# Top-2 expert layer: token lists of the first two tiles made ahead of the full lists, and the first tile's rows scaled on ScalarE

### What is the reference?

```python
def _L1_ffn_ref(hidden_states, rn_g, rn_b, router_w, router_b, ln_g, ln_b, w1, b1, w2, b2):
    normed = _layernorm(hidden_states, rn_g, rn_b)
    logits = (jnp.einsum('bld,ed->ble', normed, router_w) + router_b).astype(jnp.float32)
    top_w, top_idx = jax.lax.top_k(logits, K)
    top_w = jax.nn.softmax(top_w, axis=-1).astype(hidden_states.dtype)
    onehot = jax.nn.one_hot(top_idx, E, dtype=top_w.dtype)
    combine = jnp.einsum('blke,blk->ble', onehot, top_w)
    out = jnp.zeros_like(hidden_states)
    for e in range(E):
        h = _layernorm(hidden_states, ln_g[e], ln_b[e])
        h = jax.nn.gelu(jnp.einsum('bld,di->bli', h, w1[e]) + b1[e], approximate=False)
        h = jnp.einsum('bli,id->bld', h, w2[e]) + b2[e]
        out = out + combine[..., e:e + 1] * h
    return out
```

### What does the change do?

Two lists of two tiles each are made first from narrow columns (`soon`), with the same place marks, and GpSimd gathers tiles 0 and 1 by them; the other gathers wait for the full lists as before. The full lists' products come after, with GpSimd's part of their columns now made by VectorE. The lane table moves to the end of VectorE's routing work, the products of ones around the lists become fewer, and ScalarE scales tile 0's rows instead of VectorE.

```diff
+                def scale_first():
+
+                    e.wait_ge(s_t, 1)
+                    e.wait_ge(s_in[0], columns_landed(0))
+                    for k in range(2):
+                        m = e.activation(rT[:, 0, k, :], T[0][:, P * k:P * k + P], ACT.Identity, bias=col[:, 0, NJ + 2 + k:NJ + 3 + k],
+                                         scale=col[:, 0, NJ + k:NJ + k + 1])
+                    m.then_inc(s_te, 1)
+
                 head.scalar(e)
+                scale_first()
                 for n in range(tiles):
                     r, i = n % 2, entry_of(n)
                     if mixed_tile(n) is None:
 
                 e.memset(gate[:], 0.0).then_inc(s_z, 1)
                 head.vector(e)
-                evac(0)
...
                                          compute_op=ALU.add).then_inc(s_os[n % YR], 16)
 
                 head.pool(e)
-                for n in range(AHEAD):
+                for n in range(SOON):
+                    fetch(n)
+                head.listed(e)
+                for n in range(SOON, AHEAD):
                     fetch(n)
                 head.stored(e)
...
+def list_tokens(c, e, tokens, lists, n, f, ii, s):
+
+    part, tile = (lists[:, n * i:n * i + n] for i in (1, 2))
+    c(e.tensor_copy(f, part))
+    c(e.scalar_tensor_tensor(f, tile, float(P), f, ALU.mult, ALU.add))
+    c(e.tensor_copy(ii, f))
+    skip = n - tokens.shape[1]
+    e.tensor_scalar(tokens, ii[:, skip:], TOK - 1, None, ALU.bitwise_and).then_inc(s, 1)
+
+
+def list_table(c, e, table, lists, n, f, ii, s_tab, first=0):
+
+    used = lists[:, 0:n]
+    list_tokens(c, e, table[:, first:, 0], lists, n, f[:, 0, :], ii, s_tab)
     c(e.scalar_tensor_tensor(f[:, 1, :], used, -float(SKIP), f[:, 0, :], ALU.mult, ALU.add))
     e.tensor_scalar(table[:, :, 1], f[:, 1, :], float(SKIP), None, ALU.add).then_inc(s_tab, 1)
...
                 e.wait_ge(s_by, 1)
                 e.tensor_tensor(cb[:], cs[:], t8[:, 2, :].unsqueeze(1).to_broadcast(sh), ALU.add).then_inc(s_by, 1)
                 for k in range(2):
-                    e.wait_ge(s_rt, k + 1)
-                    list_scaled(e, rhs[k], None, ttile[k][:], s_sd[1])
+                    e.wait_ge(s_rs, k + 1)
+                    list_scaled(e, soon[k], None, ttile[k][:], s_ss[1])
                 e.wait_ge(K["s_kept"], 32 * (NT // GT))
+                e.wait_ge(s_st, 1)
+
+            def listed(e):
                 e.wait_ge(s_tab, 1)
 
...
-                keep_clock(e, F, K, 40)
+                keep_clock(e, F, K, 36)
                 for k in range(2):
-                    if k == 1:
-                        keep_clock(e, F, K, 2)
+                    for q in range(2):
+                        e.wait_ge(s_ss[q], k + 1)
+                    i = list_eight(e, F[:, 0:3 * SOON], ohp[k], soon[k], k == 0, k == 1, s_oh, NT // PG * k, lambda: None)
+                i.then_inc(s_cn, 1)
+                keep_clock(e, C, K, 4)
+                for k in range(2):
                     for q in range(2):
                         e.wait_ge(s_sd[q], k + 1)
-                    i = list_eight(e, L[:, 256:256 + 3 * SLOTS], ohp[k], rhs[k], k == 0, k == 1, s_oh, NT // PG * k,
-                                   lambda: keep_clock(e, F, K, 2))
+                    i = list_eight(e, L[:, 256:256 + 3 * SLOTS], ohp[k], rhs[k], k == 0, k == 1, s_oh, NT // PG * k, lambda: None)
                 i.then_inc(s_cn, 1)
-                keep_clock(e, F, K, 10)
                 e.wait_ge(s_od, AT_GATES)
                 e.transpose(G[0:2 * NT, 0:P], gcat[:].rearrange("p o t -> p (o t)"), K["identf"][:]).then_inc(s_gc, 1)
-                keep_clock(e, F, K, 12)
+                keep_clock(e, F, K, 2)
 
             def route_scalar(e):
                 before.scalar(e)
                 e.wait_ge(s_cn, 2)
                 e.activation(cs[:], Cv, ACT.Copy).then_inc(s_by, 1)
                 e.wait_ge(s_io, N_IO)
+                for k in range(2):
+                    e.wait_ge(s_rs, k + 1)
+                    list_scaled(e, soon[k], part, None, s_ss[0])
                 for k in range(2):
                     e.wait_ge(s_rt, k + 1)
...
+
+                def places(dst, n, k, s):
+                    shape = [P, NT, n]
+                    e.tensor_tensor(dst[:, :, 0, :], stl[:, k, :].unsqueeze(2).to_broadcast(shape),
+                                    slots[:, 0:n].unsqueeze(1).to_broadcast(shape), ALU.is_equal).then_inc(s, 1)
+
+                def tile_column(k):
+                    e.wait_ge(s_rt, k + 1)
+                    list_scaled(e, rhs[k], None, ttile[k][:], s_sd[1])
                 for k in range(2):
-                    e.tensor_tensor(rhs[k][:, :, 0, :], stl[:, k, :].unsqueeze(2).to_broadcast(sh2),
-                                    slots[:].unsqueeze(1).to_broadcast(sh2), ALU.is_equal).then_inc(s_rt, 1)
+                    places(soon[k], SOON, k, s_rs)
                 for k in range(2):
                     mark_eight(e, ohp[k], spos[:, k, :], place[:], s_oh)
-
-                c(e.tensor_tensor(lg1[:], lf1[:], lend[:, 0:E1 - 1].unsqueeze(1).to_broadcast([P, NL, E1 - 1]), ALU.is_ge))
-                c(e.tensor_reduce(ls[:, 0, :], lg1[:], axis=AX.X, op=ALU.add))
-                c(e.tensor_tensor(ls[:, 1, LANES:NL], ls[:, 0, LANES:NL], ls[:, 0, 0:NL - LANES], ALU.not_equal))
-                c(e.scalar_tensor_tensor(ls[:, 1, :], lf1[:, :, 0], lend[:, E1 - 1:E1], ls[:, 1, :], ALU.is_lt, ALU.mult))
-                e.tensor_copy(ltab[:], ls[:]).then_inc(s_et, 1)
+                places(rhs[0], SLOTS, 0, s_rt)
                 e.wait_ge(s_cn, 3)
-                list_table(c, e, table, L[:, 256:256 + 3 * SLOTS], SLOTS, lf, li[:], s_tab)
-                e.wait_ge(s_tab, 2)
-                e.tensor_scalar(table[:, :, 2], table[:, :, 1], SKIP + TOK - 1, None, ALU.bitwise_and).then_inc(s_tab, 1)
-                e.tensor_scalar(table2[:], table[:, PAIRS:SLOTS, 1], TOK, None, ALU.bitwise_xor).then_inc(s_tab, 1)
+                list_tokens(c, e, table[:, 0:SOON, 0], F[:, 0:3 * SOON], SOON, lfs[:], lis[:], s_st)
+                tile_column(0)
+                places(rhs[1], SLOTS, 1, s_rt)
+                tile_column(1)
+
                 e.wait_ge(s_ex, 1)
                 c(e.tensor_scalar(pp, ed, 1.0, None, ALU.add))
                 c(e.reciprocal(pp, pp))
                 o(e.tensor_scalar(gcat[:, 0, :], pp, gates[:, 7:8], None, ALU.mult))
                 o(e.tensor_tensor(gcat[:, 1, :], gcat[:, 0, :], ed, ALU.mult))
                 assert o.count == AT_GATES
+                e.wait_ge(s_cn, 4)
+                list_table(c, e, table, L[:, 256:256 + 3 * SLOTS], SLOTS, lf, li[:], s_tab, SOON)
+                e.wait_ge(s_tab, 2)
+                e.tensor_scalar(table[:, :, 2], table[:, :, 1], SKIP + TOK - 1, None, ALU.bitwise_and).then_inc(s_tab, 1)
+                e.tensor_scalar(table2[:], table[:, PAIRS:SLOTS, 1], TOK, None, ALU.bitwise_xor).then_inc(s_tab, 1)
+
+                c(e.tensor_tensor(lg1[:], lf1[:], lend[:, 0:E1 - 1].unsqueeze(1).to_broadcast([P, NL, E1 - 1]), ALU.is_ge))
+                c(e.tensor_reduce(ls[:, 0, :], lg1[:], axis=AX.X, op=ALU.add))
+                c(e.tensor_tensor(ls[:, 1, LANES:NL], ls[:, 0, LANES:NL], ls[:, 0, 0:NL - LANES], ALU.not_equal))
+                c(e.scalar_tensor_tensor(ls[:, 1, :], lf1[:, :, 0], lend[:, E1 - 1:E1], ls[:, 1, :], ALU.is_lt, ALU.mult))
+                e.tensor_copy(ltab[:], ls[:]).then_inc(s_et, 1)
```

More of the change, by code:

```diff
@@ L781 @@
 SKIP = 1 << 16
+SOON = 2
 def clear_rows(e, table, K):
@@ L942, with __init__ @@
 class Head:
-    def __init__(self, sync, tensor, scalar, vector, pool, stored, gates=None, late=None):
+    def __init__(self, sync, tensor, scalar, vector, pool, stored, gates=None, late=None, listed=None):
         self.sync, self.tensor, self.scalar, self.vector, self.pool = sync, tensor, scalar, vector, pool
-        self.stored, self.gates, self.late = stored, gates, late
+        self.stored, self.gates, self.late, self.listed = stored, gates, late, listed
 def tile_banks(nc, ctx, pre):
@@ L2549, in top2_layer @@
         s_od, s_gc, s_gt = sem("d_od"), sem("d_gc"), sem("d_gt")
-        s_sd = [sem("d_scaled_act"), sem("d_scaled_pool")]
+        s_sd = [sem("d_scaled_act"), sem("d_scaled_dve")]
+        s_rs, s_st, s_ss = sem("d_rt_soon"), sem("d_tab_soon"), [sem("d_soon_act"), sem("d_soon_pool")]
         def entry(e, n, k, top):
@@ L2630, in top2_layer @@
             rhs = [sb2(f"rhs{i}", [P, NT, 3, SLOTS], BF16) for i in range(2)]
+            soon = [sb2(f"soon{i}", [P, NT, 3, SOON], BF16) for i in range(2)]
+            lfs, lis = sb2("lfs", [P, SOON]), sb2("lis", [P, SOON], I32)
             lf = sb2("lf", [P, 2, SLOTS])
@@ L2796, in route_vector @@
                 assert o.count == AT_GATES
+                e.wait_ge(s_cn, 4)
[8 more added lines that the diff above has]
+                e.tensor_copy(ltab[:], ls[:]).then_inc(s_et, 1)
             K["w_ready"] = 2
```

(3 more changed lines are left out.)

### What did one profiled run look like?

How to read it: one execution, slowest core, us unless ns; L and a number is a source line. 1 busy time by engine, 2 the same in 40 slices (tenths; PEclk the granted TensorE clock), 3 DMA queues, 4 the chain that set the end, 5 groups by cost and what they waited for, 6 DMA issues and landing times.

```text
span 725.3 us, 16125 instructions
## 1 busy us (share of the span) xinstructions
PE 671.6 (93%) x5116; PEld 538.6 (74%) x5122; DVE 368.1 (51%) x1125; ACT 314.3 (43%) x843; POOL 360.9 (50%) x566
## 2 busy tenths in 40 slices
PE   4889999999999999998999888999999999999995
PEld 2446666666759999996876544899896899789964
DVE  3578888997568454534788777121113121312220
ACT  3456666656453433332587650423232232332321
POOL 6355555543035756343267773645545454555323
PEclk9999999999999999999999999999999999999998
DMA  6986666661939999924144364679995657364521
GB/s 207 192 193 132 135 132 132 133 116 57 336 113 367 378 378 377 327 85 125 31 69 66 65 219 160 193 211 302 314 268 129 168 139 218 68 165 113 123 31 16
DMA packets 153143, 126.58 MB, mean 175 GB/s; under 512 B 51265, under 2 KB 142700, under 8 KB 153066
## 3 DMA queue, kind: packets, MB, share of 16 engines
q1 hardware_dynamic: 143258, 113.02, 55.1%
q0 software_dynamic: 9808, 12.60, 8.3%
HBM read 163.24 MB, written 23.87 MB: 258 GB/s over the span
## 4 chain that ended last, share of the span: by engine, by line
PE 62%; DVE 11%; SPq 7%; DMA 6%; issue 6%; ACT 6%; POOL 1%; ACTq 0%; DVEq 0%; POOLq 0%
PE e_HP L1299 12%; PE e_Y L1337 10%; PE e_HP L1041 8%; PE e_Y L1053 8%; PE O L692 3%; DVE a_nm L540 3%; ACT a_pexp L396 3%; PE S L1948 2%; DMA c_flat<-c_att 2%; SPq L2553 2%; PE e_HP L1948 2%; PE S L658 2%; PE e_Y L1351 1%; PE S L676 1%; PE c_U L2268 1%
## 5 line engine op out<-in xcount | busy, mean ns | idle before, releaser
L1382 ACT ACTIVATE w_down<-e_HP,e_col 128x128 f32<-128x128 f32 x256 | 73.1, 369 | 143.1 <-PE e_HP L1299 137.7
L1299 PEld LDWEIGHTS e_HP<-e_rT,w_up 128*128 128x128 f32 x1024 | 118.6, 192 | 5.3 <-issue 3.0
L1299 PE MATMUL e_HP<-e_rT,w_up 128*128 128x128 f32 x1024 | 120.3, 276 | 1.9 <-issue 1.0
L1480 POOL DMA_INDIRECT out<-e_yo,d_table x38 | 61.1, 1608 | 117.1 <-DVE e_yo L1436 87.6
L1337 PE MATMUL e_Y<-w_down 128*128 128x256 f32 x512 | 115.7, 379 | 0.0
L1337 PEld LDWEIGHTS e_Y<-w_down 128*128 128x128 f32 x512 | 94.9, 190 | 11.8 <-DMA w_down<-L_ffn_w_in 0.2
L1433 DVE TENSOR_TENSOR e_yo<-e_Y,e_b2b 128x256 f32<-128x256 f32 x35 | 14.8, 424 | 161.8 <-PE e_Y L1337 140.4
L540 DVE TENSOR_REDUCE a_nm<-S 128x2 f32<-128x512 f32 x128 | 83.0, 682 | 18.2 <-PE S L660 18.2
L396 ACT ACTIVATE a_pexp<-S 128x1024 f32<-128x1024 f32 x64 | 64.0, 1014 | 23.6 <-PE S L680 19.1
L1086 ACT ACTIVATE e_hT<-e_HP,e_col 128x128 f32<-128x128 f32 x128 | 36.5, 369 | 58.2 <-PE e_HP L1041 55.8
L1041 PEld LDWEIGHTS e_HP<-e_rT,w_up 128*128 128x128 f32 x512 | 59.5, 192 | 2.2 <-DVE e_rT L1099 1.5
(11 more groups left out here) (406 smaller groups left out, 1252.7 us busy)
## 6 DMA issues: line engine op xcount, KB each, us to landing
w_up<-L_ffn_w_in SPq DMA_DIRECT2D x38, 1024.0 KB
w_down<-L_ffn_w_in SPq DMA_DIRECT2D x32, 1024.0 KB
w_up<-L_ffn_W_in SPq DMA_DIRECT2D x16, 1024.0 KB, 9.1
w_down<-L_ffn_W_in SPq DMA_DIRECT2D x16, 1024.0 KB, 11.3
scr<-a_parts SPq DMA_DIRECT2D x48, 128.0 KB
e_b2b<-L_ffn_b_in SPq DMA_DIRECT2D x48, 128.0 KB, 5.7
x_sb<-L_ffn_w_in SPq DMA_DIRECT2D x6, 1024.0 KB
ctx_sb<-L_ffn_w_in SPq DMA_DIRECT2D x6, 1024.0 KB
```

Of the source, the lines that this page charges most:

```text
L1299: m = e.matmul(HP[i % 2][:, j, :], w1[:, s, k, P * j:P * j + P], rT[:, r, k, :], start=(k == 0), stop=(k == 1))
L1382: m = e.activation(hT[:, r, j, :], HP[i % 2][:, j, :], ACT.Gelu, bias=col[:, n % 4, j:j + 1])
L1480: e.indirect_dma_start(outs, at, yo[:, n % YR], None, bounds_check=TOK - 1, oob_is_err=False, compute_op=ALU.add).then_inc(s_os[n % YR], 16)
```

### How long did it take before?

| | us |
|---|---|
| median of 3 runs | 727.37 (727.12 to 727.92) |
| the profiled execution's own time | 727.13 |
| span of the profile | 725.3 |
| TensorE busy | 671.6 (93% of the span) |
| tile places known in the routing stage (end of `d_spos`) | 441.43 |
| 12 products of ones before the first turn of rows | 451.05, for 2.77 |
| first turn of rows (`e_T`) | 453.67, for 0.38 |
| first product with an expert's weights (`e_HP`) | 454.93 |

### Faster or slower?

The edit hardly moved the run time (-0.43%).

The changed kernel took 725.08 us (median of 12 runs, 722.33 to 728.18) against 727.88 us of the kernel before (12 runs, 725.13 to 730.68). The ratio is 0.9957, 95% interval 0.9936 to 0.9978; of 727.88 us that is 3.1 us less, between 1.6 and 4.7. Single runs of either kernel are spread over 5.6 and 5.9 us, so the mechanism is read from the traces and the times only bound it.

The account below looks back on a forecast made before the run. TensorE was taken to set the pace after the first tile, 7.2 us per tile. Tile 0's 1.6 us head start was mostly lost waiting for tile 1's weights, giving 727.0 us, range 725.5 to 728.0.

Parts of the forecast that it names:

- the length of the marks: VectorE's place marks in the routing stage: counted at 4.35 us, ending near 446.2 us instead of 447.1.
- tile 0's first product: TensorE's first product of tile 0: claimed to start some 1.6 us earlier, rows turned near 452.0 instead of 453.67.
- the load of tile 1's weights: Load asked for only after the gates are stored: claimed near 453.6 us, against 453.44 before.
- the gates: Gates' store at the routing stage's end: claimed near 452.0 us instead of 451.55, waiting for the later full lists.
- the time would stay the same: Whole kernel: 727.0 us predicted, with a chance of 0.69 that the time stays within 0.2%.
- the loss at tile 1: Start of tile 1: between 0.4 us earlier and as before, tile 0's 1.6 us turning into a wait for weights.
- The estimate that these weights landed only shortly before they were needed: Tile 1's 1 MB of weights, kernel before: estimated by bytes moved to land only shortly before the product at 459.15 us.

### Why the prediction missed: VectorE's marks were slow only beside GpSimd

All steps are counted in us from the moment at which the routing stage knows the places of all pairs in their tiles. The marks are VectorE's four instructions that make the one-hot columns of these places.

- **The main cause.** The kernel is faster because tile 1's first product, behind which the tiles follow one another, starts 1.79 us earlier (17.72 before, 15.93 with the change; 15.98 in a second execution). The marks took 4.35 us before, because GpSimd multiplied two wide columns beside them; with that work gone from beside them they take 2.59 us. The gates are stored 1.52 us earlier and tile 1's weights asked for 1.76 us earlier. With two products of the old size put back on GpSimd, 1.85 us came back on VectorE, tile 1 started at 17.34 us, and the time was 0.9989 of the kernel before (0.9964 to 1.0013). That kernel still had the early gathers, the scaling on ScalarE and the fewer products of ones: with slow marks all of these together brought tile 1 forward by 0.38 us.
- **The step that failed: the length of the marks.** The prediction carried the 4.35 us over as if they were a property of the instruction, and put the marks' end 4.8 us after the places; it was 2.8. The steps behind them, which it counted on from there, came about 2 us before their forecasts: tile 0's first product at 9.86 us instead of 11.9, and the load of tile 1's weights at 10.25 instead of 12.2. The clue stood in the trace of before: two of the four marks took 0.68 us and two 1.61, with GpSimd's two products of 1.56 us running over the slow ones. With the columns moved to VectorE in the kernel before, all four marks took 0.68 us.
- **How the two engines met.** Each slow mark ended 0.55 us after the GpSimd product beside it, in the kernel before twice, and once more with the products put back. The Trainium skill, page "SBUF — State Buffer", section "Who interferes with whom", states that a VectorE instruction with two inputs in SBUF contends with a GpSimd instruction that reads SBUF. The Trainium skill says there too that the ports which the two engines share are an exclusive lock. The trace agrees: the marks read two SBUF tiles, took 0.68 us free and 1.61 us beside a GpSimd product, and ended only after it.
- **What followed from it: the gates.** The prediction had the gates stored 10.6 us after the places, later than the 10.12 before, since they now wait for the later full lists. They were stored at 8.60, and the load of tile 1's weights, which is issued behind them, moved from 12.01 to 10.25 us. That the time would stay the same hung on this load not coming earlier.
- **Right in kind: the loss at tile 1.** Tile 0 started 3.64 us earlier (1.6 were predicted), and 1.85 of that was lost before tile 1. The wait was put down to tile 1's weights alone. In the change it ended with tile 2's gather, which still stands behind the full lists (1.74 us); with a third tile in the first lists it went over to the weights (1.51 us), and tile 1 came only 0.20 earlier. Both hold it. The estimate that these weights landed only shortly before they were needed in the kernel before fits: where TensorE waited for them, its product came 5.64 and 5.85 us after their load was issued, and before the change 5.71 us lay between the two.
- **The early gathers are needed too.** With the gathers held behind the full lists, and the marks as short as in the change, the kernel took 1.0055 of the time before (1.0032 to 1.0078). Tile 1 started 3.26 us later than before; 2.55 of these came from products that ran at a granted clock of 0.50 after TensorE had waited 4.32 us. With the columns of the kernel before moved to VectorE, which frees the marks but keeps the old order, tile 1 came 0.28 us earlier and the time shows no gain. So neither part, as tried here, brings much alone; together they bring 1.79 us.
- **What stays open.** Tile 1 moves by 1.8 us, and the measured gain is 3.1 us (1.6 to 4.7) in one comparison of the two kernels and 2.3 us (0.1 to 4.6) in another. Both hold 1.8, and nothing further was found that the change moves: from tile 1's first product to the end the two profiled executions with the old order took 266.2 and 267.1 us and the six with the new order 264.9 to 266.6, which overlap. TensorE's single waits in this stretch, of up to 2 us, come at other tiles in each execution. Nor does TensorE set the pace alone: in the kernel before, the chain that ended last from 461 to 676 us is the products of lines 1299 and 1337 for two thirds, not almost wholly, and from 503 to 556 us it runs through SyncE's loads. The head start came through that part, as from tile 1's first product to the product behind it, the first of line 1326 (1327 in the changed kernel), 97.4 us passed before and 97.5 and 96.8 us in the two executions of the change. How much of the gain ScalarE's scaling of tile 0 carries is not known.

### What carries over to other kernels?

Before the duration of a VectorE instruction is carried over into a changed schedule, look at its minimum and maximum in the trace and at what GpSimd does over it: an instruction of one shape that takes 0.68 us once and 1.61 us another time may be waiting, although the trace counts it as busy. Work that leaves GpSimd can then decide whether a reordering pays: here the reordering moved tile 1 by 0.38 us with slow marks and by 1.79 us with free ones. When a train of tiles is started earlier, the second tile needs its rows, its weights and every gather that the program order puts in front of it as early as the first, or, as here, half of the head start is handed back.

### What did the runs show of the hardware?

TensorE's clock fell in the routing stage in most of the kernels with fewer products of ones. In the profiles of the kernel before and of the same kernel with GpSimd's columns on VectorE, the granted clock was 1.00 from 440 to 461 us. In five of the six profiles with the new order it fell to 0.50, the lower of its two levels (1.2 instead of 2.4 GHz), while the lists were made. In the change's own profile this was from 447 to 450 us (window and length, busy us of PE, PEld, DVE, ACT and POOL with their counts, granted clock, DMA share, GB/s):

```profile
447.00:450.00 3.00, 2.66 (x30) 2.66 (x31) 2.51 (x7) 0.79 (x1) 2.20 (x2) 0.50 0.83 235
```

The 32 products of the full lists took 3.07 us there and 1.16 + 1.18 us with three tiles in the first lists, where the clock stayed at 1.00. TensorE's work ahead was nearly the same in both: the narrow list products and four products of ones, with waits of 0.56 and 0.65 us in the change (the clock fell during the second) and of 0.63 and 0.66 us with three tiles. So the fewer products of ones are not shown to be the whole cause, and what decides between the two stays open. The gates were stored at 8.60 us at the low clock and at 8.22 with three tiles, so the change pays part of its gain back in clock. The clock fell again behind longer waits: the first tile's first 24 products, 2.94 us at full clock, took 5.49 us after a wait of 4.32 us (gathers held behind the full lists) and 4.57 us after one of 2.49 us (tile 0 scaled on VectorE).
